# Making the queries between the first batch's key and value pieces, and turning the down weights in four shares beside the later batches

### What is the reference?

```python
# x (4, 512, 512), ctx (4, 1601, 512), mask (4, 1601)
h = layernorm(x)
q, k, v = h @ Wq.T + bq, ctx @ Wk.T + bk, ctx @ Wv.T + bv
scores = clip(where(mask, clip(q k^T / sqrt(32), -50, 50), -1e4), -50, 50)
c = softmax(scores) @ v
delta = rs * (c @ Wo.T + bo)
x = x + layernorm(delta) * gamma + beta
y = fwht(layernorm(x) * SU_ug) / 64
y = silu(y @ W_gate.T * scale_g) * (y @ W_up.T * scale_u)
y = fwht(y * SU_dp) / 64 @ W_down.T * (Wscale_dp * 64)     # fwht over 2048
x = x + y
```

### Which lines change?

The stage `queries` is gone, and with it the transform on GpSimd. `context` now starts at once. The keys and values of the first context piece are made first; each of the pieces 0 to 3 of batch 0 is followed by the transposes of one batch's normalised rows, and each of the pieces 1 to 4 has the projection of that batch's queries between its keys and its values (order: batches 1, 2, 3, 0; the last stays in SBUF). The down weights are rotated in four shares of 128 columns: eight butterfly operations on VectorE, four matmuls of 512 columns, 16 scalings, a split, and two stores. One share lies in piece 0 and 1 of each later batch, ahead of the output projection, and a second one of batch 1 in pieces 3 and 4. The queries of batches 1 to 3 are loaded once these shares are stored.

```diff
@@ class DownWeights (class Butterflies, on GpSimd with PARTS = 8, is gone)
+    PARTS = 4
+    FW = H // PARTS
+    def butterfly(self, nc, dve, part, o):
+        s, k = divmod(o, 2)
+        z = 1 << s
...
+        nc.vector.tensor_tensor(di[:, :, k], si[:, :, 0], si[:, :, 1], ALU.subtract if k else ALU.add).then_inc(self.fly, 1)
+    def rotation(self, nc, pe, part):
+        pe.wait_ge(self.fly, (part + 1) * self.OPS)
+        for i, bank in enumerate(self.banks):
+            nc.tensor.matmul(bank, self.had[:, 0], self.fl[:, i * self.PER_BANK:(i + 1) * self.PER_BANK], start=True, stop=True).then_inc(self.turned, 1)
+    def scale(self, nc, dve, part):
...
+            for k in range(self.PER_BANK):
+                c = i * self.PER_BANK + k
+                nc.vector.scalar_tensor_tensor(self.wdf[:, c], bank[:, k * self.FW:(k + 1) * self.FW], self.su[:, c:c + 1],
+                                               self.ws[:, part * self.FW:(part + 1) * self.FW], ALU.mult, ALU.mult).then_inc(self.scaled, 1)
@@ class Queries (takes over the work of queries())
+    ORDER = list(range(1, B)) + [0]
+    def transposes(self, nc, pe, i):
+        pe.wait_ge(self.xn_done, (i + 1) * ST)
+        for c in range(HC):
+            if i:
+                pe.wait_ge(self.lo, (i - 1) * HC + c + 1)
+            for j in range(ST):
+                last = nc.tensor.transpose(self.banks[c][:, j * P:(j + 1) * P], self.xt[i % 2][:, j, c * P:(c + 1) * P], self.ident[:])
+            last.then_inc(self.t_done, 1)
+    def project(self, nc, pe, i):
+        pe.wait_ge(self.w_lo, 3 * HC)
+        pe.wait_ge(self.x_lo, (i + 1) * HC)
+        for k in range(HC):
+            split_product(nc, self.banks[k], lambda t, c: self.targets[2][:, t, c, k * P:(k + 1) * P], lambda t, c: self.xT[:, t, c]).then_inc(self.done, 1)
@@ context, sync
                 def query(b):
-                    at_least(sp, scores_done, b * PAIRS_B)
-                    sp.dma_start(q[:].bitcast(F32), scr["q"][b]).then_inc(q_in, 16)
+                    sp.wait_ge(scores_done, b * PAIRS_B)
+                    sp.wait_ge(down.stored, (max(FIRST_TURN[b], SECOND_TURN) + 1) * 32)
+                    sp.dma_start(q[:, :, 0].bitcast(F32), scr["q"][b, :, :, 0]).then_inc(q_in[0], 16)
+                    sp.dma_start(q[:, :, 1:].bitcast(F32), scr["q"][b, :, :, 1:]).then_inc(q_in[1], 16)
@@ context, scalar, before the exponentials of batch 0
+                        act.wait_ge(wo_out, 16)
                         act.wait_ge(ugw_out, 16)
@@ context, vector
+                def first_piece():
+                    qu.weights_lo(nc, dve, 0)
+                    proj.split_lo(nc, dve, 0, 0)
+                    qu.weights_lo(nc, dve, 1)
...
+                    keys_lo(0, 0)
+                    proj.split_lo(nc, dve, 0, 1)
+                    qu.norm(nc, dve, 0)
+                    qu.weights_lo(nc, dve, 2)
+                def query_piece(p):
+                    qu.rows_lo(nc, dve, p - 1)
+                    keys_lo(0, p)
+                    if p < B:
+                        qu.norm(nc, dve, p)
+                    qu.query_lo(nc, dve, p - 1)
...
+                        if p == 0:
+                            for o in range(HC):
+                                down.butterfly(nc, dve, FIRST_TURN[b], o)
+                        if p == 1:
+                            chain.normalise(nc, dve, room, b - 1)
+                            chain.front_lo(nc, dve, room, b - 1)
+                            down.scale(nc, dve, FIRST_TURN[b])
+                            down.split_lo(nc, dve, FIRST_TURN[b])
@@ context, tensor
                         keys(b, p)
+                        if b == 0 and p == 0:
+                            pe.wait_ge(qu.w_lo, 2 * HC)
+                        if b == 0 and 1 <= p <= B:
+                            qu.project(nc, pe, p - 1)
+                        if b == 1 and p == 4:
+                            second_turn(b)
                         weighted(b, p)
+                        if b == 0 and p < B:
+                            if p == 0:
+                                pe.wait_ge(qu.consts_in, 3 * 16)
+                            qu.transposes(nc, pe, p)
...
                         if b and p == 1:
-                            pe.wait_ge(acc_out, b * HC)
-                            pe.wait_ge(tot_out, b * HC)
-                            chain.out_proj(nc, pe, room, b - 1)
+                            first_turn(b)
+                            chain.out_proj(nc, pe, room, b - 1, lambda j: pe.wait_ge(down.scaled, down.free(FIRST_TURN[b], j)))
```

More of the change, by code:

```diff
@@ L374, in rotation @@
             nc.tensor.matmul(r.bank(c), self.had[:, c % 2], r.xR[:, pair + 1], start=False, stop=True).then_inc(self.rot_done, 1)
-class Butterflies:
-    PARTS = 8
+class DownWeights:
+    PARTS = 4
     IC = INTER // P
     FW = H // PARTS
[L383 to L401, removed]
@@ new lines, with __init__, tile @@
+    PER_BANK = H // FW
+    OPS = 2 * (IC.bit_length() - 1)
+    def __init__(self, m, slab, banks, had):
+        def tile(name, at, dt=F32):
+            return m.at(name, [P, self.IC, self.FW], slab + at * FULL * 4, dt)[:]
+        self.fl, self.spare, self.wdf = tile("fl", 0), tile("spare", 1), tile("wdf", 1)
+        self.hi, self.lo = tile("wdhi", 0, F32R), tile("wdlo", 1, F32R)
+        self.ws, self.su = m.sb("ws_dp", [P, H]), m.sb("su_dp", [P, self.IC])
+        self.banks, self.had = banks, had
+        self.consts_in, self.ws_done, self.loaded, self.fly, self.turned, self.scaled, self.hi_done, self.lo_done, self.stored = (
+            m.sem("down_" + n) for n in ("consts_in", "ws_done", "loaded", "fly", "turned", "scaled", "hi_done", "lo_done", "stored"))
@@ new lines, in load_consts, with load, store @@
+    def load_consts(self, eng, io):
+        eng.dma_start(self.ws[:], bcast(io["ws_dp"], H)).then_inc(self.consts_in, 16)
+        eng.dma_start(self.su[:], io["su_dp"]).then_inc(self.consts_in, 16)
+    def load(self, eng, io, part):
+        at_least(eng, self.stored, part * 32)
+        eng.dma_start(self.fl, io["wdT"].rearrange("(c p) n -> p c n", p=P)[:, :, part * self.FW:(part + 1) * self.FW]).then_inc(self.loaded, 16)
+    def store(self, eng, scr, part):
+        cols = slice(part * self.FW, (part + 1) * self.FW)
+        eng.wait_ge(self.hi_done, (part + 1) * self.PARTS)
+        eng.dma_start(scr["wd"][:, :, 0, cols], self.hi.bitcast(F32)).then_inc(self.stored, 16)
+        eng.wait_ge(self.lo_done, (part + 1) * self.PARTS)
+        eng.dma_start(scr["wd"][:, :, 1, cols], self.lo.bitcast(F32)).then_inc(self.stored, 16)
@@ new lines, in scale_columns @@
+    def scale_columns(self, nc, dve):
+        dve.wait_ge(self.consts_in, 32)
+        nc.vector.tensor_scalar(self.ws[:], self.ws[:], 1.0 / float(np.sqrt(INTER)), None, ALU.mult).then_inc(self.ws_done, 1)
+    def butterfly(self, nc, dve, part, o):
+        s, k = divmod(o, 2)
+        z = 1 << s
+        if o == 0:
+            dve.wait_ge(self.loaded, (part + 1) * 16)
+        if s:
+            dve.wait_ge(self.fly, part * self.OPS + 2 * s)
+        si, di = (x.rearrange("p (a two z) n -> p a two (z n)", two=2, z=z) for x in ((self.fl, self.spare) if s % 2 == 0 else (self.spare, self.fl)))
+        nc.vector.tensor_tensor(di[:, :, k], si[:, :, 0], si[:, :, 1], ALU.subtract if k else ALU.add).then_inc(self.fly, 1)
@@ new lines, in free, with split_hi, split_lo @@
+    def free(self, part, i):
+        return part * self.IC + (i + 1) * self.PER_BANK
+    def split_hi(self, nc, act, part):
+        for i in range(len(self.banks)):
+            own = slice(i * self.PER_BANK, (i + 1) * self.PER_BANK)
+            act.wait_ge(self.scaled, self.free(part, i))
+            nc.scalar.activation(self.hi[:, own], self.wdf[:, own], ACT.Copy).then_inc(self.hi_done, 1)
+    def split_lo(self, nc, dve, part):
+        for i in range(len(self.banks)):
+            own = slice(i * self.PER_BANK, (i + 1) * self.PER_BANK)
+            dve.wait_ge(self.hi_done, part * len(self.banks) + i + 1)
+            nc.vector.tensor_tensor(self.lo[:, own], self.wdf[:, own], self.hi[:, own].bitcast(F32), ALU.subtract).then_inc(self.lo_done, 1)
@@ L648, in context @@
     SCALE = 1.0 / float(np.sqrt(HD))
-    IC = INTER // P
-    NWD = 4
-    STEP = {}
-    for p in range(NP - 1):
-        for place in ("second chunk", "last chunk") + (("first values",) if 1 <= p <= IC - 2 * (NP - 1) else ()):
-            STEP[p, place] = len(STEP)
-    assert len(STEP) == IC
+    FIRST_TURN, SECOND_TURN = (None, 0, 2, 3), 1
     with ExitStack() as stack:
@@ L734, in hand_over, with first @@
                     sp.wait_ge(ugw_out, 16)
+                    sp.wait_ge(down.stored, down.PARTS * 32)
                     sp.wait_ge(chain.xs_stored, (B - 1) * 16)
                     hand.load(sp, io, scr)
-                for b in range(B):
-                    for p in range(2, NP):
-                        piece(b, p)
```

(181 more changed lines are left out.)

360 lines of the change are left out of this document (108 added, 252 removed).

### What does the profiler show before the change?

The page is one execution under the profiler, slowest core; times in us unless marked ns, Lnnn a source line. Parts: engine busy times, 40 slices in busy tenths (PEclk is TensorE's granted clock), DMA queues, the critical chain, the costliest instruction groups (busy, mean ns, idle before and its releaser), DMA issues. The chain is left out here.

```text
span 1661.8 us, 25708 instructions
## 1 busy us (share of the span) xinstructions
PE 1513.3 (91%) x10712; PEld 1021.2 (61%) x10712; DVE 960.2 (58%) x1459; ACT 744.2 (45%) x913; POOL 150.7 (9%) x163
## 2 busy tenths in 40 slices
PE   2563998998989998989998999988999999999998
PEld 2452773336863337943357843357788888888886
DVE  6631548994639983659965579947334243333333
ACT  1130438993249982459962379932222122121211
POOL 6666120001000001000000000010000000000000
PEclk9786998999999999989999999999999999999999
DMA  9464571005320005310033250044101011010001
GB/s 275 114 203 120 193 267 52 15 9 147 118 76 9 9 15 165 117 52 8 15 85 102 80 228 15 9 149 162 51 26 51 1 51 36 15 51 25 1 26 76
DMA packets 64164, 133.77 MB, mean 80 GB/s; under 512 B 22440, under 2 KB 42168, under 8 KB 58808
## 3 DMA queue, kind: packets, MB, share of 16 engines
q1 hardware_dynamic: 49048, 74.26, 13.4%
q0 software_dynamic: 15008, 57.97, 10.7%
HBM read 88.93 MB, written 43.25 MB: 80 GB/s over the span
## 5 line engine op out<-in xcount | busy, mean ns | idle before, releaser
L871 ACT ACTIVATE cx_probs<-cx_sc,proj_mbias 128x1024 f32<-128x1024 f32 (+1 forms) x416 | 442.7, 1114 | 40.5 <-PE cx_sc L1066 32.7
L987 DVE TENSOR_SCALAR cx_probs<-cx_probs 128x1024 f32<-128x1024 f32 (+1 forms) x416 | 270.6, 686 | 31.7 <-ACT cx_probs L871 30.2
L956 DVE TENSOR_TENSOR cx_padd<-cx_probs,cx_probs 128x1024 f32<-128x1024 f32 x192 | 234.1, 1219 | 0.8
L1066 PEld LDWEIGHTS cx_sc<-cx_q,cx_kt 32*128 32x128 f32 (+1 forms) x2496 | 103.4, 183 | 201.6 <-ACT cx_probs L871 187.2
L1079 PE MATMUL cx_acc<-cx_probs,cx_vt 128*32 128x512 f32 (+1 forms) x1664 | 221.6, 605 | 3.7 <-DVE cx_probs L987 3.7
L1066 PE MATMUL cx_sc<-cx_q,cx_kt 32*128 32x512 f32 (+1 forms) x2496 | 206.0, 432 | 17.8 <-ACT cx_probs L871 14.4
L136 PE MATMUL cx_sc<-proj_cs,proj_wk 128*128 128x256 f32 (+1 forms) x1344 | 173.7, 289 | 48.9 <-POOL cx_ones L755 40.2
L136 PEld LDWEIGHTS cx_sc<-proj_cs,proj_wk 128*128 128x128 f32 x1344 | 167.1, 195 | 57.6 <-POOL cx_ones L755 40.7
L136 PE MATMUL cx_sc<-proj_wv,proj_cs 128*128 128x512 f32 (+1 forms) x624 | 161.9, 416 | 4.6 <-DVE cx_kt L931 4.6
L136 PEld LDWEIGHTS cx_sc<-proj_wv,proj_cs 128*128 128x128 f32 (+1 forms) x624 | 118.2, 192 | 39.4 <-issue 10.2
L1091 PE MATMUL cx_tot<-cx_padd,cx_ones 128*32 128x256 f32 x1536 | 120.8, 390 | 0.0
(11 more groups left out here) (209 smaller groups left out, 1753.0 us busy)
## 6 DMA issues: line engine op xcount, KB each, us to landing
proj_raw<-in_ctxT SPq DMA_DIRECT2D x24, 512.0 KB, 3.7
scr_q<-qu_qs SPq DMA_DIRECT2D x4, 2048.0 KB, 6.6
scr_wd<-cx_wds POOLq DMA_DIRECT2D x16, 512.0 KB, 3.3
cx_q<-scr_q SPq DMA_DIRECT2D x4, 2048.0 KB, 9.2
cx_wo<-scr_wo POOLq DMA_DIRECT2D x3, 2048.0 KB, 13.5
scr_xs<-cx_xs POOLq DMA_DIRECT2D x3, 2048.0 KB, 6.8
qu_xt<-in_x SPq DMA_DIRECT2D x4, 1024.0 KB, 15.9
qu_fl<-in_wdT POOLq DMA_DIRECT2D x8, 512.0 KB, 7.3
```

What stands on the lines that cost most here:

```text
L871: nc.scalar.activation(prob(N)[0:r], sc[n % NSC][0:r], ACT.Exp, bias=mbias[0:r, b, t:t + 1], scale=SCALE).then_inc(exp_done, 1)
L956: nc.vector.tensor_tensor(padd[z][(g * QP + j) % 2][:], prob(2 * i + z)[:], prob(2 * i + 2 + z)[:], ALU.add).then_inc(added[z], 1)
L987: nc.vector.tensor_scalar(prob(N)[0:r], prob(N)[0:r], LOW, HIGH, ALU.max, ALU.min).then_inc(clip_done, 1)
L1066: last = nc.tensor.matmul(sc[(2 * i + h // 2) % NSC][0:r, h % 2], kt[own, z, c, t * P:t * P + r], q[own, y, c], start=n == 0, stop=n == 2)
```

### What were the times without the change?

| | us |
|---|---|
| median of 3 runs | 1665.86 (1662.44 to 1669.15) |
| profiled execution, its own time | 1663.85 |
| span of its profile | 1661.8 |
| TensorE matmul busy | 1513.3 (91%) |
| VectorE busy | 960.2 (58%) |
| ScalarE busy | 744.2 (45%) |
| GpSimd busy | 150.7 (9%) |

### What was expected?

The prediction took the kernel to be bound by its stage border until the first scores. From 1665.9 us it took off 74 for earlier first scores and added 28 given back: 1620 us, range 1596 to 1642.

### Faster or slower?

| | before | after |
|---|---|---|
| median, us | 1666.71 (1662.44 to 1669.15, 4 runs) | 1598.24 (1596.23 to 1601.44, 4 runs) |
| profiled execution, its own time | 1663.85 | 1598.80 |
| span of its profile | 1661.8 | 1597.0 |

A forecast was written before the change was run, and what follows sets the result against it.

The forecast's parts named there:

- the first scores then start at about 180 us: Batch 0's first attention scores on TensorE: predicted at about 180 us instead of 254.13, 74 us earlier.
- The first keys were put at 17 us: Start of the kernel: keys can start at about 17 us, once key weights and one piece are loaded and split.
- TensorE's work was put at 148 us: Up to the first scores: 102 us of pieces, less 16.5 of down weights' matmuls, plus 50.2 query products and 12.4 transposes.
- Waits were put at 15 us: Ahead of the first scores and exponentials: stalls for the first row norms and the output and up weights' stores, 15 us.
- 28 us given back: Batches 1 to 3: down weights' matmuls of 16.5 us return and new waits add 12 us, 28 us in all.
- 12 as waits: Batches 1 to 3: waits for butterflies ahead of the output projection and batch 1's queries behind a late store, 12 us.
- The way to slower: Query work takes turns, 18 us more per batch; shares cost 15 us in each later batch: 1723 us; chance of slower 0.03.

### Why was the prediction right in outcome and where its steps missed?

**The outcome.** The forecast was 1620 us, within 1596 to 1642; measured were 1598.2. The direction and the place of the gain were right, but the time lies at the low edge of the range, because the sum for the first scores was 25 us too large.

**The main cause.** The kernel gains because TensorE reaches the attention of batch 0 99.6 us earlier: the first exponential starts at 156.9 us instead of 256.5. Runs with parts of the change divide this. With GpSimd's transform left out of the old kernel, the first exponential started at 209.3 us and the kernel took 1622.6 us: 47.2 us. With GpSimd's transfers put back, but not its arithmetic, it started at 216.8 us and the kernel took 1629.7 us, so 39.7 of the 47.2 us belong to the arithmetic. With the new kernel's queries put in one block ahead of the keys, it started at 179.2 us and the kernel took 1621.6 us: 22.3 us later than with the queries between the pieces. Of these, 18.0 us are the order on TensorE (the first scores came at 172.5 us, not 154.5), and 4.3 us are a longer wait of ScalarE for the store of the up weights. The 30.1 us between 209.3 and 179.2 were not run apart. By the traces, 10.5 us lie ahead of the first keys, where the old border still made TensorE wait 8.5 us, and 24.0 us between first keys and first scores, where the 16 turning matmuls of the down weights (16.5 us busy) are gone; the 4.3 us of that wait go off again (all rounded).

**The step that failed: "the first scores then start at about 180 us".** They started at 154.54. That sum had three terms, all too large.
- The first keys were put at 17 us and came at 13.5.
- TensorE's work was put at 148 us and took 136.5 (141.0 from first keys to first scores, less 4.5 idle). The old kernel's 50.2 us of query products and 12.4 of transposes were taken over, but those came from a stage full of waits, with a mean granted clock of 0.92 up to the last product: 24 products took 6.9 to 7.4 us in three of its blocks and 5.7 to 5.8 in the others, and the first 32 transposes took 7.8 us, in blocks of 8 behind waits. In the new order, at 0.97, a batch's products took 10.9 us and its transposes 3.1 for the first and 1.7 for a later one, 52 us for all four, from start to start, instead of 62.6.
- Waits were put at 15 us and were 4.5. The chain of row norms hid but for 3.1 us ahead of the first transposes. VectorE's row scalings took 543 ns and not 1023, once GpSimd did no arithmetic beside them, which makes the chain 1.9 us shorter per batch. The stores of the output and up weights held the first exponential up by 0.3 us. The other waits of TensorE were 0.6 and 0.8 us.

**Right in size, wrong in its parts: 28 us given back.** The three gaps between the exponentials of one batch and the next grew by 28.9 us. The prediction had 16.5 us of that as turning matmuls of the down weights on TensorE and 12 as waits, among them one of batch 1's scores for late queries. That last one did not come: they waited 0.9 us, for ScalarE's values. That the total fits is partly luck. With VectorE's butterflies left out of the new kernel it took 1572.3 us and the gaps shrank by 22.9 us; with the turning matmuls and scalings left out too it took 1569.3 us, and the gaps shrank by 1.4 more. So the butterflies cost the time and, once they are gone, the matmuls almost nothing; the matmuls were not left out with the butterflies in place. Ahead of each output projection a share's matmuls fill a wait of 2.7 us that TensorE has without them. In two batches of three the projection's first 24 products then also took 5.7 us instead of 7.3 and 7.1, at the higher clock. Two thirds of the butterflies' cost, 15.6 us, fall on batch 1, which carries two shares; 9.3 of them lie around the second share. There TensorE waited 6.9 us for the butterflies, and its granted clock was 0.71 from 361 to 371 us, across the end of that wait: four matmul passes took 3.75 us instead of 1.88. The remaining 4.6 us of the gaps are there with nothing turned; they come with the loads, splits and stores of the shares or with the later load of the queries, which were not run apart.

**The way to slower did not happen.** It had norms, splits and query products take turns, for 18 us more per batch. Between the pieces they did not; made in one block they did in part, but a batch took 4.2 us more (16.8 instead of 12.6), and the kernel at 1621.6 us was still faster than before.

**Left open.** The new kernel took 3.2 us more after the last exponential and 2.7 in the four stretches of exponentials. Of the 3.2, TensorE's wait there for VectorE's first step behind the last output projection has 1.7: it was 3.0 us in the two kernels with butterflies on VectorE and 1.3 to 1.7 in the five without, and the whole stretch took 578.5 and 578.1 us in the two and 575.3 to 576.0 in the others. How the butterflies, all done by then, would do this is open. Single runs of the new kernel differ by up to 5.2 us, nearly as much as the two together.

### What carries over to other kernels?

Work in a prologue that runs with waits and a reduced clock is not worth its old busy time once it is laid between products that keep TensorE full: price it from a dense stretch of the same trace. When small work is given to an engine beside a full TensorE, price the chain that it lengthens, not TensorE's added matmuls; those may land in a wait that is there already, as the 2.7 us ahead of the first two output projections in the old trace. Two portions in one batch lost 15.6 us here, against 3.7 and 3.6 for one; a second portion in another place was not run.

### What did the runs show of the hardware?

VectorE was slower beside GpSimd's arithmetic, but not in every instruction. In the old kernel's query stage the row scaling in SBUF (512 columns) took 1023 ns on average beside GpSimd's butterflies, 654 ns when GpSimd only issued transfers, and 543 ns with GpSimd idle. A multiplication of a 128x4 tile with itself took 1000 ns before and 163 ns after the change, the next one, of two such tiles, 164 and 162. The row statistics took 678 ns beside the butterflies and 680 with GpSimd idle, and the query splits, which read PSUM, 747 and 749 ns. Two of these rows of the kernel before:

```profile
L571 DVE BATCH_NORM_STATS2 qu_stats<-qu_xt 128x6 f32<-128x512 f32 x16 | 9.9, 678 | 7.0 <-DMA all_ident<-in_ident 7.0
L102 DVE TENSOR_TENSOR qu_tmp<-qu_inv 128x4 f32<-128x4 f32 x4 | 4.0, 1000 | 0.1
```

The Trainium skill, "SBUF — State Buffer", section "Who interferes with whom", says that VectorE and GpSimd share a pair of ports, held for a whole instruction by whichever starts first, and that scalings and operations with two SBUF inputs can need it while an operation with a single SBUF input outside the fast modes does not. The trace agrees in which instructions are slowed: 1023 against 543 ns for the scaling, 678 against 680 for the statistics. Not each one that can need the ports was slowed, as the two multiplications show.
